# Token embedding in eight straight steps: hardware moments for each tile, two buffers of projected rows, separate waits for the small inputs

## What was changed

Statistics: instead of two reductions, a square and four small operations a step, VectorE issues one moments instruction (`bn_stats`) a tile, one addition for the means, and one combined operation for `XC`; four small operations after the last step make all variances. `hT` gets two buffers. The small inputs get three semaphores instead of one: the factors (now issued first), the weights, the biases. ScalarE runs a one-column sigmoid as soon as the factors are there. The loops of TensorE, GpSimd and VectorE are written out.

```diff
...
+        warm = m.sb("warm", [P, 1])
...
-        mean = m.sb("mean", [P, WT])
+        moments = m.sb("moments", [P, TILES, 6])
+        means = m.sb("means", [P, TILES])
+        apart = m.sb("apart", [P, TILES])
+        spread = m.sb("spread", [P, TILES])
         var = m.sb("var", [P, TILES])
         shifted = m.sb("shifted", [P, TILES])
...
-        hT = m.sb("hT", [C, 2, W // 2])
+        hT = m.sb("hT", [C, 2, 2, HALF])
         pH = m.ps("pH", [P, 2, 512])
-        pC = m.ps("pC", [C, 2, 512])
...
         def _(act):
+            act.dma_start(factor[:], d["tok_factor"]).then_inc(factor_in, 16)
             act.dma_start(wtok[:], d["wtok"]).then_inc(weights_in, 16)
-            act.dma_start(factor[:], d["tok_factor"]).then_inc(weights_in, 16)
-            act.dma_start(biases[:, 0, :], d["b_base"].partition_broadcast(P)).then_inc(weights_in, 16)
-            act.dma_start(biases[:, 1, :], d["b_spline"].partition_broadcast(P)).then_inc(weights_in, 16)
-            act.dma_start(g[:], d["g"].partition_broadcast(P)).then_inc(weights_in, 16)
-            act.wait_ge(weights_in, 80)
+            act.dma_start(biases[:, 0, :], d["b_base"].partition_broadcast(P)).then_inc(biases_in, 16)
+            act.dma_start(biases[:, 1, :], d["b_spline"].partition_broadcast(P)).then_inc(biases_in, 16)
+            act.dma_start(g[:], d["g"].partition_broadcast(P)).then_inc(biases_in, 16)
+            act.wait_ge(factor_in, 16)
+            act.activation(warm[:], factor[:, 0:1], ACT.Sigmoid)
...
             def take_rows(n):
                 for half in range(2):
                     act.wait_ge(hT_ready, 2 * n + half + 1)
-                    if n:
-                        act.wait_ge(h_ready, n)
-                    act.activation(hT[:, half, :], pC[:, half, :], ACT.Copy).then_inc(hT_made, 1)
-
-            act.sem_inc(hT_made, 2)
-            for n in range(BATCH * STEPS):
-                b, own = n // STEPS, slice(n % STEPS * W, (n % STEPS + 1) * W)
+                    if n >= 2:
+                        act.wait_ge(h_ready, n - 1)
+                    act.activation(hT[:, n % 2, half, :], pC[:, half, :], ACT.Copy).then_inc(hT_made, 1)
...
+            for n in range(STEPS):
                 for f in range(2):
-                    act.activation(feat[:, n % 2, f, :], x2[:, b, own], ACT.Sigmoid,
+                    act.activation(feat[:, n % 2, f, :], x2[:, own(n)], ACT.Sigmoid,
                                    scale=factor[:, f:f + 1]).then_inc(sigmoids_made, 1)
                 if n:
                     take_rows(n - 1)
...
             def embed(n):
-                pe.wait_ge(silu_made, n.of(1) + 1)
-                pe.wait_ge(sigmoids_made, n.of(2) + 2)
+                pe.wait_ge(silu_made, n + 1)
+                pe.wait_ge(sigmoids_made, 2 * n + 2)
                 for half in range(2):
-                    pe.wait_ge(hT_made, n.of(2) + (half + 1))
+                    if n:
+                        pe.wait_ge(hT_made, 2 * (n - 1) + half + 1)
                     last.then_inc(hT_ready, 1)
...
             def turn(n):
-                pe.wait_ge(hT_made, n.of(2) + 4)
-                pe.wait_ge(h_free, n.of(1) + 1)
-                pe.sem_inc(pe_gate, 1)
+                pe.wait_ge(hT_made, 2 * n + 2)
+                if n >= 2:
+                    pe.wait_ge(h_made, n - 1)
...
                 last.then_inc(h_ready, 1)
...
-            pe.wait_ge(weights_in, 80)
-            embed(At(0))
-            with pe.Fori(0, BATCH * STEPS // 2 - 1) as i:
-                for n in (At(1, i), At(2, i)):
-                    embed(n)
-                    turn(n.plus(-1))
-            last_step = At(BATCH * STEPS - 1)
-            embed(last_step)
-            turn(last_step.plus(-1))
-            turn(last_step)
+            pe.wait_ge(weights_in, 16)
+            embed(0)
+            for n in range(1, STEPS):
+                embed(n)
+                turn(n - 1)
+            turn(STEPS - 1)
...
+            for n in range(STEPS):
+                pool.wait_ge(sigmoids_made, 2 * n + 1)
+                pool.tensor_tensor(feat[0:C, n % 2, 0, :], feat[0:C, n % 2, 0, :], x2[0:C, own(n)],
+                                   ALU.mult).then_inc(silu_made, 1)
...
-            dve.sem_inc(h_free, 2)
-            dve.wait_ge(weights_in, 80)
+            dve.wait_ge(biases_in, 48)
             chain.then(dve.tensor_tensor(bias[:], biases[:, 0, :], biases[:, 1, :], ALU.add))
...
-            with dve.Fori(0, BATCH * STEPS // 2) as i:
-                for j in range(2):
-                    chain.enter(i * (2 * STATS) + (j * STATS + 1))
-                    dve.wait_ge(h_ready, 2 * i + (j + 1))
-                    tiles = bass.ds(i * (2 * WT) + j * WT, WT)
-                    dve.tensor_tensor(H[:, tiles, :], pH[:, j, :].rearrange("p (t c) -> p t c", c=C),
-                                      bcast(bias[:], 1, WT), ALU.add).then_inc(h_free, 1)
-                    dve.wait_ge(h_free, 2 * i + (j + 3))
-                    dve.sem_inc(dve_gate, 1)
-
-                    chain.then(dve.tensor_reduce(sums[:], H[:, tiles, :], AX.X, ALU.add))
-                    chained()
-                    chain.then(dve.tensor_scalar(mean[:], sums[:], 1.0 / C, None, ALU.mult))
-                    chained()
-                    chain.then(dve.tensor_tensor(XC[:, tiles, :], H[:, tiles, :], bcast(mean[:], 2, C), ALU.subtract))
-                    chained()
-                    chain.then(dve.tensor_tensor(square[:], XC[:, tiles, :], XC[:, tiles, :], ALU.mult))
-                    chained()
-                    chain.then(dve.tensor_reduce(sums[:], square[:], AX.X, ALU.add))
-                    chained()
-                    chain.then(dve.tensor_scalar(mean[:], sums[:], 1.0 / C, None, ALU.mult))
-                    chained()
-                    chain.then(dve.tensor_copy(var[:, tiles], mean[:]))
-                    chain.leave(STATS, 0)
-            chain.n = 1 + BATCH * STEPS * STATS
+            for n in range(STEPS):
+                tiles = tiles_of(n)
+                dve.wait_ge(h_ready, n + 1)
+                dve.tensor_tensor(H[:, tiles, :], pH[:, n % 2, :].rearrange("p (t c) -> p t c", c=C),
+                                  bcast(bias[:], 1, WT), ALU.add).then_inc(h_made, 1)
+                dve.wait_ge(h_made, n + 1)
+                for t in range(n * WT, (n + 1) * WT):
+                    last = dve.bn_stats(out=moments[:, t, :], in_=H[:, t, :])
+                last.then_inc(moments_made, 1)
+                dve.wait_ge(moments_made, n + 1)
+                dve.tensor_tensor(means[:, tiles], moments[:, tiles, 1], moments[:, tiles, 4], ALU.add).then_inc(means_made, 1)
+                dve.wait_ge(means_made, n + 1)
+                chain.then(dve.scalar_tensor_tensor(out=XC[:, tiles, :], in0=bcast(means[:, tiles], 2, C), scalar=-0.5,
+                                                    in1=H[:, tiles, :], op0=ALU.mult, op1=ALU.add))
+            chain.then(dve.tensor_tensor(apart[:], moments[:, :, 1], moments[:, :, 4], ALU.subtract))
+            chain.then(dve.tensor_tensor(spread[:], moments[:, :, 2], moments[:, :, 5], ALU.add))
+            chain.ready()
+            chain.then(dve.scalar_tensor_tensor(out=apart[:], in0=apart[:], scalar=0.25, in1=apart[:],
+                                                op0=ALU.mult, op1=ALU.mult))
+            chain.ready()
+            chain.then(dve.scalar_tensor_tensor(out=var[:], in0=spread[:], scalar=1.0 / C, in1=apart[:],
+                                                op0=ALU.mult, op1=ALU.add))
             chain.ready()
             dve.tensor_scalar(shifted[:], var[:], LN_EPS, None, ALU.add).then_inc(var_made, 1)
```

More of the change, by code:

```diff
@@ L167, in token_embedding @@
     WT = W // P
-    STEPS = SEQ // W
+    HALF = W // 2
+    STEPS = BATCH * SEQ // W
     with ExitStack() as ctx:
         m = Scope(nc, ctx, "tok")
-        x2 = m.sb("x2", [P, BATCH, SEQ])
+        x2 = m.sb("x2", [P, BATCH * SEQ])
         wtok = m.sb("wtok", [P, 2, C])
         factor = m.sb("factor", [P, 2])
+        warm = m.sb("warm", [P, 1])
         biases = m.sb("biases", [P, 2, C])
@@ L177, in token_embedding @@
         feat = m.sb("feat", [P, 2, 2, W])
-        square = m.sb("square", [P, WT, C])
-        sums = m.sb("sums", [P, WT])
-        mean = m.sb("mean", [P, WT])
+        moments = m.sb("moments", [P, TILES, 6])
+        means = m.sb("means", [P, TILES])
+        apart = m.sb("apart", [P, TILES])
+        spread = m.sb("spread", [P, TILES])
         var = m.sb("var", [P, TILES])
@@ L185, in token_embedding @@
         norm = m.sb("norm", [P, TILES])
-        hT = m.sb("hT", [C, 2, W // 2])
+        hT = m.sb("hT", [C, 2, 2, HALF])
         pH = m.ps("pH", [P, 2, 512])
-        pC = m.ps("pC", [C, 2, 512])
+        pC = m.ps("pC", [C, 2, HALF])
+        factor_in = m.sem("factor_in")
         weights_in = m.sem("weights_in")
-        x_in = [m.sem(f"x_in{n}") for n in range(BATCH * STEPS)]
```

(88 more changed lines are left out.)

## The computation

```python
def tok(x, bases, W_spline, b_spline, W_base, b_base):      # x: (2, 64, 64, 64)
    x_flat = transpose(x.reshape(2, 64, 4096), (0, 2, 1))
    base_out = silu(x_flat) @ W_base.T + b_base
    spline = sigmoid(x_flat[..., None] * bases)              # three features a channel
    return base_out + spline.reshape(2, 4096, 192) @ W_spline.T + b_spline

def layernorm(x, eps=1e-5):
    m, v = mean(x, -1), var(x, -1)                           # over 64 channels
    return (x - m) / sqrt(v + eps)

h = tok(x, ...)
h = h + gated_attention(layernorm(h), ...)
h = h + ffn(layernorm(h), ...)     # causal attention and experts
```

## Where the time went without the edit

| | us |
|---|---|
| time, median of 3 runs | 2254.47 (2249.64 to 2254.86) |
| time of the profiled execution | 2255.46 |
| span of the profiled execution | 2253.2 |
| 13 to 28 us: busy PE / DVE / ACT / POOL, granted clock | 9.84 / 0.17 / 8.81 / 6.75, 1.00 |
| 28 to 53 us: the same | 20.84 / 20.84 / 15.74 / 12.38, 1.00 |
| 53 to 84 us: the same | 6.06 / 22.72 / 4.99 / 1.07, 0.67 |
| 84 to 104 us: the same | 13.22 / 14.02 / 6.46 / 5.94, 0.67 |

### One profiled run, no edit

How to read it: one execution, slowest core, us unless ns; L and a number is a source line. 1 busy time by engine, 2 the same in 40 slices (tenths; PEclk the granted TensorE clock), 3 DMA queues, 4 the chain that set the end, 5 groups by cost and what they waited for, 6 DMA issues and landing times. The chain is left out here.

```text
span 2253.2 us, 29877 instructions
## 1 busy us (share of the span) xinstructions
PE 2045.4 (91%) x10740; PEld 1177.5 (52%) x10740; DVE 1578.6 (70%) x2021; ACT 1392.1 (62%) x2120; POOL 470.7 (21%) x523
## 2 busy tenths in 40 slices
PE   5499999999999997689999999999999998589998
PEld 2278888788888885333333333233233333555655
DVE  4677777767777776678778878776676642676665
ACT  4367777777777775235566666777777766234443
POOL 3262111200000000512242120000000000067775
PEclk9699999999999998679999999999999999599999
DMA  3000000000000000100000000000000000368774
GB/s 86 1 1 1 1 1 1 1 1 1 1 1 1 1 1 13 33 15 12 16 15 8 15 8 8 8 1 8 8 1 8 8 15 1 92 146 197 173 169 98
DMA packets 40690, 66.10 MB, mean 29 GB/s; under 512 B 17091, under 2 KB 28003, under 8 KB 40547
## 3 DMA queue, kind: packets, MB, share of 16 engines
q1 hardware_dynamic: 39827, 64.09, 12.1%
q10 hardware_dynamic: 720, 0.13, 0.0%
HBM read 52.10 MB, written 2.36 MB: 24 GB/s over the span
## 5 line engine op out<-in xcount | busy, mean ns | idle before, releaser
L1521 DVE TENSOR_REDUCE ca.peaks<-ca.pM 128x2 f32<-128x1024 f32 (+3 forms) x576 | 628.0, 1132 | 254.9 <-PE ca.pM L1249 136.3
L1417 ACT ACTIVATE ca.probs<-ca.pS 128x512 f32<-128x512 f32 (+3 forms) x1152 | 591.6, 560 | 274.8 <-PE ca.pS L1268 200.6
L1268 PE MATMUL ca.pS<-ca.QT,ca.KT 99*128 99x512 bf16 (+3 forms) x1152 | 422.1, 372 | 35.5 <-ACT ca.probs L1417 31.2
L1249 PE MATMUL ca.pM<-ca.KT,ca.QT 96*128 96x512 bf16 (+3 forms) x1152 | 382.9, 373 | 29.9 <-DVE ca.peaks L1521 23.3
L662 ACT ACTIVATE ga.attn<-ga.pS 128x1024 f32<-128x1024 f32 x256 | 263.1, 1028 | 185.1 <-PE ga.pS L562 139.7
L785 DVE TENSOR_TENSOR ga.attn_lo<-ga.attn,ga.attn_hi 128x1024 fp32r<-128x1024 f32 x256 | 320.8, 1253 | 26.4 <-DVE ga.attn_hi L779 1.4
L1268 PEld LDWEIGHTS ca.pS<-ca.QT,ca.KT 99*128 99x128 bf16 x1152 | 110.6, 98 | 345.3 <-ACT ca.probs L1417 310.0
L1288 PE MATMUL ca.pO<-ca.probs,ca.VA 128*32 128x512 f32 (+3 forms) x2304 | 289.1, 574 | 0.0
L664 ACT ACTIVATE ga.attn<-ga.attn 128x1024 f32<-128x1024 f32 x256 | 271.6, 1061 | 8.1
L779 DVE CAST ga.attn_hi<-ga.attn 128x1024 fp32r<-128x1024 f32 x256 | 190.0, 742 | 77.7 <-ACT ga.attn L664 73.4
L575 PE MATMUL ga.pO<-ga.attn_hi,ga.Vhi 128*128 128x512 f32 x512 | 204.3, 399 | 5.4 <-DVE ga.attn_hi L779 5.4
(11 more groups left out here) (262 smaller groups left out, 2575.5 us busy)
## 6 DMA issues: line engine op xcount, KB each, us to landing
ex.wb<-wd SPq DMA_DIRECT2D x48, 320.0 KB, 8.9
ex.wb<-wd SPq DMA_DIRECT2D x24, 512.0 KB, 9.3
ex.wb<-wd SPq DMA_DIRECT2D x16, 448.0 KB
ex.wb<-wd SPq DMA_DIRECT2D x40, 128.0 KB
tok.x<-x SPq DMA_DIRECT2D x16, 256.0 KB, 8.5
ca.QT<-ca.QP SPq DMA_DIRECT2D x32, 96.0 KB, 2.3
ca.QT<-ca.QP SPq DMA_DIRECT2D x32, 64.0 KB, 2.0
out<-all.H SPq DMA_DIRECT2D x8, 256.0 KB, 2.8
```

Source lines behind the costliest of these rows:

```text
L1249: last = pe.matmul(pM[:, h, 0:keys], QT[0:STACK, n % 3, h, t * P:(t + 1) * P], KT[0:STACK, b, h // 2, c * CH:c * CH + keys], start=True, s ...
L1268: last = pe.matmul(pS[:, h % 2, q0:CH], KT[:, b, h // 2, (c * CT + t) * P:(c * CT + t + 1) * P], QT[:, n % 3, h, q0:CH], start=True, stop= ...
L1417: act.activation(probs[:, e % 2, hh, q0:CH], pS[:, hh % 2, q0:CH], ACT.Exp, scale=float(HD) ** -0.5).then_inc(probs_made, 1)
L1521: dve.tensor_reduce(peaks[:, t, 2 * k:2 * k + 2, c:c + 1].rearrange("p h c -> p (h c)"), pM[:, 2 * k:2 * k + 2, 0:keys], AX.X, ALU.max).th ...
```

## On the chip

Faster: a run takes 1.1% less time than it did.

The changed kernel takes 2227.68 us (median of four runs, 2224.92 to 2228.20). The kernel before has a median of 2252.33 us over four runs beside it (2249.64 to 2254.86). The ratio is 0.9887 with a 95% interval of 0.9873 to 0.9901: 1.1% faster, 24.65 us by the medians.

What follows compares the result with a forecast made beforehand. VectorE was taken to bound the embedding's second part, TensorE after the change. Savings of 16.8 us in the steps and 4.5 at the start, about 21, plus 1 for clock: 2254.5 - 22 = 2232 us, range 2226 to 2239.

Steps and rivals of the forecast that it cites:

- what the embedding saves comes off the whole time: Embedding, head of a serial chain: gated attention reads all of `scale`, so its saving shortens the whole time; 21 us summed.
- The old step: Embedding's second part before: VectorE needs 51.5 us for eight steps, 6.4 us a step, and bounds it.
- 0.8 us of slack a step: Embedding, VectorE: operations may be held while GpSimd multiplies, but have 0.8 us of slack a step.
- the feared case: Embedding: moments instructions held 2.9 us by GpSimd's multiply, vector step stays 6.4 us, about 2254 us; within 0.3% chance 0.03.
- The new vector step: Embedding, VectorE: moments 1.2 us, bias addition 0.69, small addition near 0.2, `XC` and short waits give 3.5 us.
- TensorE's cadence: Embedding, TensorE sets the step after the change: 4.3 us instead of 5.03, counted seven times.
- 16.8: Embedding, first bias addition to variances: 7 x 4.3 + 3.5 + 1.1 = 34.7 us against 51.5, 16.8 us less.
- The second row buffer: Embedding, second `hT`: removes TensorE's 0.74 us wait for ScalarE, which waited for the turn; step becomes 4.3 us.
- The early start: Embedding's start: early sigmoid takes off table load (1.28 us) and the last small input's wait; stage starts 4.5 us earlier.
- a higher clock of TensorE: Gated attention: TensorE idles less before it, which may lift its clock there, 1 us.

## Afterwards

### Why the prediction was right in its total and wrong in some of its terms

The prediction was 2232 us, with 2226 to 2239 as the range; the kernel takes 2227.68 us. Of the 4.3 us between, 2.1 is the kernel before, taken as 2254.47 us and at 2252.33 in the comparison, and 2.65 is a gain of 24.65 us where 22 was forecast; rounding makes up the rest. It said that what the embedding saves comes off the whole time, and this holds: the embedding hands over to gated attention 23.9 us earlier (58.99 against 82.88), and gated attention ends 23.8 us earlier.

The main cause of the gain is that VectorE no longer bounds the embedding: from the first bias addition to the complete variances the stage takes 31.7 us instead of 51.5. Its step, 6.44 us on average before, now fits into the 4.21 us in which TensorE, busy for 25.35 of 25.40 us, projects one step and turns another. With the old statistics put back alone, in straight code, the handover is 10.2 us later than in the changed kernel (69.2 against 59.0 us) and the kernel takes 2237.75 us, 10.1 more. But the moments instruction has only part of the credit. The vector step of before, 6.44 us on average, was made of three things:

| part of the old vector step | us a step | shown by |
|---|---|---|
| eight operations in straight code | 4.10 | unheld step with the loop written out, in the kernel before and in the changed one |
| form of the loop | about 1.2 | unheld step of 5.33 in the loop, 4.10 with the same operations written out |
| held by GpSimd's multiply | about 1.07 | multiply cut to 64 of 1024 tokens: 51.5 us of steps become 43.0 |

- The old step was read as 6.4 us that the vector step needs. This reading failed, though it did not hurt the total: the forecast took the measured 51.5 us off as a whole, and what the 6.4 us were made of didn't enter the sum. Its eight operations are busy for 3.96 us when nothing holds them (five of 0.69, three of 0.17). Writing out the loop alone, with nothing else changed, took 11.6 us off the handover and 10.1 off the time (9.8 us of the 11.6 by the shorter step, the rest by less holding). The prediction did not name the form of the loop at all.
- GpSimd's multiply was mentioned only as a possible threat to the new step, with 0.8 us of slack a step against it. It was already costing the old stage 8.5 us. In the new kernel it still holds the addition of the means, which takes up to 1.58 us instead of 0.17. These 1.4 us are more than the slack that was counted on. By these numbers they fit only because the unheld step was 0.8 us shorter than estimated: a held step of 4.1 us is just under TensorE's 4.21. By the forecast's own 3.5 us a held step would have been 4.9 us, so here one error covered another. The moments instructions run beside the multiply unharmed, and the feared case, a vector step of 6.4 us with the multiplies in its way, did not come.
- The new vector step was estimated at 3.5 us. Unheld it is 2.68 us (49.47 to 52.15). The operations were priced nearly right (0.69, 1.11, 0.17 and 0.69 us against 0.69, 1.2, 0.2 and at most 0.85); the waits between them cost almost nothing in straight code.
- TensorE's cadence was put at 4.3 us and is 4.21. It was counted seven times where six are spaced so: the last turn needs no projection before it and follows at once. These two terms and the step make the variance time 31.7 us instead of the predicted 34.7, 3.0 us less. With 16.8 + 4.5 + 1 = 22.3 us predicted, 3.0 more here, 0.4 less at the start and 1 less for the clock (below) give the 23.9 us that were measured.
- The second row buffer was said to take away the wait for the turn, 5.03 to 4.3 us. With one buffer in the changed kernel, and TensorE's and GpSimd's loops still written out, the cadence is 5.08 us and the handover 5.0 us later. Right; but it is worth this only because the vector step is short enough.
- The early start was put at 4.5 us. The first large sigmoid is 4.6 us earlier and the first bias addition 4.1 us; with one wait for all small inputs the handover is 4.4 us later. Right.
- 1 us was booked for a higher clock of TensorE at the start of gated attention, because it would idle less. It did idle less just ahead of that stage's first matmul (11.2 us against 19.9), but the term failed: in the first 21 us of the stage the granted clock was 0.50 (1.2 GHz) throughout, against 0.66 on average before. That cost nothing to be seen either. The stage's fourth vector split began 16.5 us in, against 16.4 before, and the whole stage took 801.7 against 801.6 us, with a granted clock of 0.98 in both; TensorE is busy for 14.4 of the 21 us even at the low clock, so its rate hardly sets this stretch. The clock had fallen in both kernels while TensorE had little or nothing to do: to 0.50 from 64 us on before, where its last projection ended at 58.7, and from 55 us on here, where it had stopped at 50.2.

The parts do not add up, since each is worth what the others leave. Early start 4.4, second buffer 5.0 and new statistics 10.2 are taken out of the changed kernel one at a time and give 19.6 of 23.9 us, while writing out VectorE's loop gives 11.6 when put alone into the kernel before. With VectorE as the bound, an early start and a second buffer are nearly lost: the changed kernel with the old statistics had its first bias addition 5.3 us earlier than the kernel before with only the loop written out, but its handover only 2.1 us earlier, because its operations met the multiplies worse (9.9 us of delay instead of 6.7).

The holding fits the Trainium skill, page "SBUF — State Buffer", section "Who interferes with whom": by that page GpSimd shares a pair of SBUF ports with VectorE, and a vector instruction with two SBUF inputs, or one in a mode that uses both ports, contends for them with a GpSimd operation that reads SBUF; the one issued second waits. The traces agree: the addition of the means, `XC`, the square, and the small scale and copy, when issued during a multiply, never finished before it (2.26 us for a copy of 0.17), while reductions, the bias addition from PSUM and the moments instructions, with one SBUF input each, kept their 0.69 and 1.11 us. It works the other way too: a multiply issued 0.08 us after a subtraction for `XC` took 2.82 us instead of 2.35.

### What to carry to other kernels

Before pricing a vector step by its period, split it: the sum of its unheld durations, the gaps between starts, and the operations that last longer than their like. Here these were 3.96, about 1.4 and 1.07 of 6.44 us, and each called for a change of its own. The small operations here, whose duration varied between 0.17 and 2.3 us at one shape, were waiting inside their own rows, where no column of idle time shows it; look for a GpSimd operation that ends at the same moment. And in a serial chain of short vector operations like this one the loop's extra instructions were 1.2 of 5.33 us, so try it written out before rewriting its arithmetic.

### What the runs showed of the hardware

- A semaphore increment between a wait and the vector operation behind it cost 0.11 us: 4.89 us for a step with seven of them, 4.10 without. The rest of the loop's form (register waits and branches) cost about 0.4 us a step, by the difference to the loop's 5.33.
- Eight moments instructions of 64 elements take 1.11 us in a row (0.21 us each by their own rows, overlapping) and were not lengthened by a GpSimd multiply beside them.
- ScalarE's table load took 1.28 us at all its places, and was over before the first x had landed once it was asked for early (6.64 to 7.92 us; the first large sigmoid waited for x until 9.72).
- With TensorE idle from 50.2 us on, its granted clock was 1.00 until 52, 0.73 on average from 52 to 55 and 0.50 from 55 to 80 us, though it was at work again for 14.4 us from 59 to 80.
